# GCN layer and low-rank FFN on one core: the preamble in another order, the first two tiles in column halves

## What was changed

The change rewrites what comes before the third tile. On VectorE the tables of the first four tiles' neighbours are made ahead of the full ones, so that their four row gathers start together; x of tile 0 is loaded and measured earlier. For tile 0, dinv of the sources no longer goes through DRAM: it is picked by a transposed one-hot product on TensorE and a masked sum. Tiles 0 and 1 are normalised, mixed, transposed and split in two column halves, each half with its own semaphores. The low parts of the FFN weights come from TensorE, which subtracts the high parts with a negated identity, and ScalarE copies them out; VectorE did this before. GpSimd makes all eight low parts of W (before: six, and VectorE two), the first six in a row. The products of the FFN weights are spread between other work of TensorE, some of them into tile 0's product. The test of whether the fast path holds is summed on TensorE. The loop from tile 3 on is left as it was.

```diff
-    EARLY = ((18, 31, 31, 48, 48), (15, 21, 37, 46, 48), (10, 27, 30, 44, 48))
+    OPENING = (18, 33, 37, 41, 45)
+    EARLY = {1: (15, 31, 31, 48, 48), 2: (10, 27, 30, 44, 48)}
...
+            load_w(0)
+            sp.dma_start(u1_t, U1.rearrange("(k p) r -> p k r", p=P)).then_inc(u1_in, 16)
+            for k in range(1, 4):
                 load_w(k)
...
+            load_w(4)
+            load(0, 0)
+            load_w(5)
+            sp.dma_start(v2_t, V2.rearrange("(r p) n -> p r n", p=P)).then_inc(v2_in, 16)
+            for k in range(6, KC):
+                load_w(k)
...
             sp.wait_ge(slots_ps, 1)
-            for t in range(2):
-                load(0, t)
+            load(0, 1)
             sp.wait_ge(dinv_ready, 1)
...
+            sp.wait_ge(uv2_ps, 2)
+            sp.wait_ge(tables_ready, 2)
+            load(0, 2)
...
-            pool.wait_ge(digits_ready, 1)
-            for k in range(4):
+            pool.wait_ge(order_ready, 1)
+            for k in range(6):
                 split_low(k)
-            pool.wait_ge(slots_ps, 1)
-            pool.memset(in_tile[:, 0:2 * D].bitcast(F32), 0.0).then_inc(g_zero, 1)
-            pool.wait_ge(tables_ready, 1)
...
+                if in_halves(m, j):
+                    pool.wait_ge(nb_sum, t)
+                    for h, high, low in ((0, hi_half, lo_half), (1, gn_hi, gn_lo)):
+                        pool.wait_ge(high, t + 1)
+                        pool.tensor_tensor(gn_r[:, half(h)], gn_t[:, half(h)], gn_hi_t[:, half(h)].bitcast(F32),
+                                           ALU.subtract).then_inc(low, 1)
+                    return
...
+                    if isinstance(m, int) and number(m, j) == -2:
+                        pool.wait_ge(gn_lo, 1)
+                        for k in range(6, KC):
+                            split_low(k)
+                        return
...
+                        low_rows(0, 1)
+                        pool.wait_ge(tables_ready, 2)
+                        stage(1, 0)
+                        return
...
-            stage(0, 0)
-            pool.wait_ge(g_zero, 3)
-            gather_rows(0, 0)
-            for k in range(4, KC - 2):
-                split_low(k)
-            pool.wait_ge(g_rest_zero, 1)
-            gather_rows(0, 1)
+            pool.wait_ge(g_zero, 2)
+            for t in range(B):
+                gather_rows(0, t)
             pool.wait_ge(dinv_out, 16)
...
+                if isinstance(m, int) and number(m, j) == -2:
+                    own_rows(0, 0)
+                    high_rows(0, 0)
+                    first_layer_low()
+                    second_layer(0)
+                    return
...
+                    high_part(0, 0)
+                    second_layer_low(0)
+                    own_rows(0, 1)
+                    high_rows(0, 1)
+                    second_layer(1)
+                    second_layer_low(1)
+                    return
...
+            dve.memset(slots_t[:, 3 * NT:6 * HT], 0.0)
+
+            def measure(at, tile_t, j, h):
+                return dve.bn_stats(ln_st[:, at, h, :], tile_t[:, j, half(h)])
+
+            dve.wait_ge(faults_ps, 1)
+            chain(dve.tensor_reduce(verdict[:, :], faults_z, AX.X, ALU.add))
+            dve.tensor_scalar(over_i[:, :], verdict[:, :], float(N), 0.0, ALU.add, ALU.is_gt).then_inc(over_ready, 1)
+            dve.wait_ge(x_in[0], 16)
+            for h in range(2):
+                measure(1, x_t, 0, h)
...
+            def row_hots(pieces):
+                for q in pieces:
+                    cols = slice(q * DSHARE, (q + 1) * DSHARE)
+                    dve.tensor_tensor(row_hot[:, cols, :], rows_z[:, cols, None].to_broadcast([P, DSHARE, P]),
+                                      iota_16[:, None, :].to_broadcast([P, DSHARE, P]), ALU.is_equal).then_inc(row_ready, 1)
...
-                dve.tensor_tensor(w_lo[:, k, :], w_stage[:, k % WB, :], w_hi[:, k, :].bitcast(F32),
-                                  ALU.subtract).then_inc(w_lo_top, 1)
+            def nearest_tables():
+
+                dve.wait_ge(consts, 12)
+                dve.wait_ge(rows_ps, 1)
+                row_hots(range(0, 1))
+                dve.wait_ge(table_ps, 1)
+                dve.tensor_scalar(near_empty, table_z[:, 0:B, 2], 0.0, float(1 << 20), ALU.is_equal, ALU.mult)
+                chain(dve.tensor_copy(near, table_z[:, 0:B, :]))
+                dve.scalar_tensor_tensor(idx_dinv[:, :], table_z[:, 0:B, 1], float(NT), near[:, :, 0], ALU.mult,
+                                         ALU.add).then_inc(idx_ready, B)
+                chain(dve.scalar_tensor_tensor(from_z, table_z[:, 0:B, 0], float(P), near[:, :, 1], ALU.mult, ALU.add))
+                dve.tensor_tensor(idx_src[:, :], from_z, near_empty, ALU.add).then_inc(idx_ready, B)
+                dve.tensor_scalar(lo_hot, iota_1[:, :], near[:, 0, 1:2], 1.0, ALU.subtract, ALU.is_equal).then_inc(lo_ready, 1)
+                dve.tensor_scalar(hi_hot, iota_t[:, 0:NT], near[:, 0, 0:1], None, ALU.is_equal)
+                row_hots(range(1, DPIECES))
+                dve.tensor_copy(table, table_z)
+                dve.tensor_copy(nb_row[:, :], table_z[:, :, 2])
+                dve.wait_ge(deg_ps, 1)
+                chain(dve.tensor_scalar(deg[:, :].rearrange("p (h t) -> p h t", h=2),
+                                        deg_z.rearrange("p (t h) -> p h t", h=2), 2.0, None, ALU.add))
+                norms(2.0)
...
+                if isinstance(m, int) and t == 0:
+                    dve.tensor_scalar(x_sc[:, j, :], ln_y[:, 1:2], own_sc[:, 0:1], None, ALU.mult)
+                    dve.scalar_tensor_tensor(x_bi[:, j, :], ln_mv[:, 1, 0:1], own_bi[:, 0:1], ln_y[:, 1:2],
+                                             ALU.mult, ALU.mult).then_inc(x_coef, 1)
+                    dve.tensor_scalar(g_sc[:, j, :], ln_y[:, 2:3], 1.0 / ROOT ** 3, g_dinv[:, j:j + 1], ALU.mult,
+                                      ALU.mult).then_inc(g_coef, 1)
+                    return
...
+            def source_dinv():
+
+                dve.wait_ge(dinv_ps, 1)
+                chain(dve.tensor_tensor(picked, dinv_z, hi_hot, ALU.mult))
+                chain(dve.tensor_reduce(g_dinv[:, 0:1], picked, AX.X, ALU.add))
+
+            def first_low_rows():
+
+                for h, high, low in ((0, hi_half, lo_half), (1, gn_hi, gn_lo)):
+                    dve.wait_ge(high, 1)
+                    dve.tensor_tensor(gn_r[:, half(h)], gn_t[:, half(h)], gn_hi_t[:, half(h)].bitcast(F32),
+                                      ALU.subtract).then_inc(low, 1)
+
+            def first_spread():
+
+                dve.tensor_scalar(spread[:, 0, :], iota_1[:, :], nb_row[:, 0:1], None, ALU.is_equal).then_inc(spread_ready, 1)
...
+                if in_halves(m, j):
+                    dve.wait_ge(xs_ready, t + 1)
+                    wait(dve, yT_ps, t)
+                    if over:
+                        dve.wait_ge(o_used, t * CL + CL + 1)
+                    for h, summed, made in ((0, nb_half, y_half), (1, nb_sum, y_ready)):
+                        dve.wait_ge(summed, t + 1)
+                        dve.scalar_tensor_tensor(y_t[:, half(h)], ps_a[:, half(h)], dinv[:, t:t + 1], xs_t[:, half(h)], ALU.mult,
+                                                 ALU.add).then_inc(made, 1)
+                    return
...
+                    if isinstance(m, int) and number(m, j) == -2:
+                        neighbour_statistics(0, 0)
+                        source_dinv()
+                        coefs(m, j)
+                        row_coefs(0, 0)
+                        neighbour_rows(0, 0)
+                        first_spread()
+                        first_low_rows()
+                        return
                     if isinstance(m, int) and number(m, j) == -1:
-                        uv_low()
+                        if over:
+                            general(0, 0)
+                        mix(0, 0, over)
+                        dve.wait_ge(x_in[1], 16)
+                        measure(1, x_t, 1, 0)
+                        low_part(0, 0)
+                        measure(1, x_t, 1, 1)
+                        neighbour_statistics(0, 1)
+                        coefs(m, j)
+                        row_coefs(0, 1)
+                        neighbour_rows(0, 1)
+                        return
+                    if isinstance(m, int) and number(m, j) == 0:
+                        remaining_tables()
+                        dve.wait_ge(x_in[2], 16)
+                        for h in range(2):
+                            measure(1, x_t, 2, h)
+                        if over:
+                            general(0, 1)
+                        mix(0, 1, over)
+                        add_bias(0, 0, 0)
+                        low_part(0, 1)
+                        neighbour_statistics(0, 2)
+                        coefs(m, j)
+                        row_coefs(0, 2)
```

(150 more changed lines are left out.)

331 lines of the change are left out of this document (181 added, 150 removed).

## The computation

```python
def layer(x, src, dst, W, b, U1, V1, b1, U2, V2, b2):          # x: 10000 x 1024; 12500 edges, sorted by dst
    deg  = segment_sum(ones, dst); dinv = rsqrt(deg)            # 10000 of the edges are self-loops
    h    = layernorm(x) @ W                                     # W: 1024 x 1024
    x    = x + relu(segment_sum(h[src] * (dinv[src] * dinv[dst])[:, None], dst) + b)
    n    = layernorm(x)
    return x + gelu(n @ U1 @ V1 + b1) @ U2 @ V2 + b2            # U1 1024x256, V1 256x64, U2 64x256, V2 256x1024
```

## The kernel as it stood

| what | value |
|---|---|
| median of 3 runs | 1266.2 us (lowest 1264.6, highest 5160.2) |
| profiled execution | 1265.53 us, its span 1263.7 us |
| PE busy | 1227.2 us (97% of the span) |
| DVE busy | 1107.5 us (88%) |
| ACT, POOL busy | 678.8 us (54%), 764.0 us (60%) |
| granted TensorE clock over the span | 0.987 of full speed |
| chain that ended last | PE 94%, DVE 5% |
| its largest line | PE ps_z L1198, the product with W, 69% |

### Its profile

One profiled execution on the slowest core, in us unless ns is written; L12 is line 12 of the kernel. 1 busy time (PEld: TensorE's weight loads), 2 busy tenths in 40 slices (PEclk: granted clock), 3 DMA queues, 4 the chain that ended last, 5 costly groups with the idle time before them and its releaser, 6 DMA issues.

```text
span 1263.7 us, 21469 instructions
## 1 busy us (share of the span) xinstructions
PE 1227.2 (97%) x6386; PEld 1034.0 (82%) x6386; DVE 1107.5 (88%) x2949; ACT 678.8 (54%) x887; POOL 764.0 (60%) x587
## 2 busy tenths in 40 slices
PE   4699999999999999999999999999999999999997
PEld 3488888888888888888888888888888888888885
DVE  8978888888888888888888888888889888888875
ACT  3335555555555555555555555555555555555553
POOL 6556655566666665556666666655566666665541
PEclk9599999999999999999999999999999999999999
DMA  6212222222222222222222222222222222222101
GB/s 241 87 49 86 90 83 80 83 80 85 96 90 91 91 85 86 83 83 84 83 87 94 92 95 82 93 81 83 81 83 84 103 84 101 84 92 86 53 34 54
DMA packets 39991, 109.97 MB, mean 87 GB/s; under 512 B 12444, under 2 KB 13532, under 8 KB 39958
## 3 DMA queue, kind: packets, MB, share of 16 engines
q1 hardware_dynamic: 26054, 89.03, 19.2%
q0 software_dynamic: 13904, 20.55, 5.9%
HBM read 89.48 MB, written 41.00 MB: 103 GB/s over the span
## 4 chain that ended last, share of the span: by engine, by line
PE 94%; DVE 5%; issue 0%; ACT 0%; POOL 0%; DVEq 0%; ACTq 0%; POOLq 0%
PE ps_z L1198 69%; PE ps_q L1257 6%; PE ps_t L1209 6%; PE ps_t L1220 5%; PE ps_q L1266 3%; PE ps_a L1155 3%; PE ps_q L1267 3%; DVE in_tile L755 1%; DVE shared L789 0%; DVE shared L799 0%; DVE ln_st L834 0%; DVE ln_st L837 0%; DVE shared L759 0%; DVE shared L750 0%; DVE shared L1007 0%
## 5 line engine op out<-in xcount | busy, mean ns | idle before, releaser
L1198 PE MATMUL ps_z<-w_hi,yt_hi 128*128 128x512 f32 x1264 | 494.4, 391 | 2.4 <-DVE yt_lo L1000 2.4
L1198 PE MATMUL ps_z<-w_lo,yt_hi 128*128 128x512 f32 x1264 | 495.7, 392 | 0.0
L1198 PE MATMUL ps_z<-w_hi,yt_lo 128*128 128x512 f32 x1264 | 495.5, 392 | 0.0
L430 POOL TENSOR_TENSOR gn_r<-shared,in_tile 128x1024 fp32r<-128x1024 f32 x79 | 190.7, 2414 | 415.1 <-issue 302.4
L567 ACT CAST yt_hi<-ps_t 128x1024 fp32r<-128x1024 f32 x79 | 80.1, 1013 | 432.7 <-PE ps_t L1209 432.7
L1198 PEld LDWEIGHTS ps_z<-w_hi,yt_hi 128*128 128x128 f32 x1264 | 238.0, 188 | 55.0 <-DVE yt_lo L1000 2.8
L1198 PEld LDWEIGHTS ps_z<-w_lo,yt_hi 128*128 128x128 f32 x1264 | 238.2, 188 | 49.4
L1198 PEld LDWEIGHTS ps_z<-w_hi,yt_lo 128*128 128x128 f32 x1264 | 238.2, 188 | 47.2
L445 POOL TENSOR_TENSOR shared<-shared 128x1024 f32<-128x1024 f32 x78 | 187.7, 2406 | 9.4 <-ACT shared L572 9.4
L437 POOL TENSOR_TENSOR xt_r<-shared,xt_r 128x1024 fp32r<-128x1024 f32 x77 | 185.5, 2409 | 0.0
L994 DVE SCALAR_TENSOR_TENSOR shared<-ps_a,dinv,shared 128x1024 f32<-128x1024 f32 x79 | 101.4, 1284 | 53.2 <-PE ps_a L1155 53.2
(11 more groups left out here) (202 smaller groups left out, 1692.6 us busy)
## 6 DMA issues: line engine op xcount, KB each, us to landing
shared<-in_x SPq DMA_DIRECT2D x78, 512.0 KB, 3.2
out<-shared SPq DMA_DIRECT2D x78, 512.0 KB, 2.6
shared<-in_L_gnn_W SPq DMA_DIRECT2D x8, 512.0 KB, 4.2
shared<-in_x,idx_src POOLq DMA_INDIRECT x79, 3.5
g_dinv<-dinv_dram,idx_dinv POOLq DMA_INDIRECT x79, 2.7
shared<-in_L_ffn_U SPq DMA_DIRECT2D x1, 1024.0 KB, 7.2
shared<-in_L_ffn_V SPq DMA_DIRECT2D x1, 1024.0 KB, 10.4
shared<-in_L_gnn_b SPq DMA_DIRECT2D x1, 512.0 KB, 4.1
```

The lines of the kernel that those rows point to most:

```text
L430: pool.tensor_tensor(gn_r[:, :], gn_t, gn_hi_t.bitcast(F32), ALU.subtract).then_inc(gn_lo, 1)
L1198: mm = pe.matmul(ps_z[:, h * H2:(h + 1) * H2], y_part, w_part, start=(k == 0 and part == 0), stop=last)
```

## Forecast, written ahead of the run

TensorE, without a gap from the first product with W, was taken as the bound. Lead 2.0 + 5.2 + 2.3 + 5.8 - 2 = 13 us, less 2 and 4 given back, is 7: 1258.5 us, range 1251 to 1265.

## Timing with the edit

Change in run time: -0.56%.

The changed kernel takes 1258.3 us (median of 4 runs, 1257.93 to 1258.43), before 1265.6 us in the same comparison. The ratio is 0.9944, its 95% interval 0.9931 to 0.9956: 7.3 us less. The 1265.6 us are a median of four that counts one execution of 5160.2 us; 13 and 12 executions of the kernel before, timed beside later runs, gave 1265.5 and 1265.7 us. The spans of the two profiled executions differ by 7.2 us (1263.7 and 1256.5).

A forecast was written before the change was run, and what follows sets the result against it.

The forecast's parts named there:

- A one-column comparison: Beside GpSimd's subtractions for W, 2.22 us against neighbours of 0.25; placed before them, 2.0 us come off the path.
- The inverse root: Its first step, 5.43 us beside GpSimd's subtractions, comes after most of them: 5.2 us off the path.
- VectorE's two low parts of W: Before the first product, VectorE's two low parts of W move to GpSimd: 2.3 us off the path.
- From the rows to the first product: Chain from neighbour rows to first product with W: 11.8 us become about 6, by overlapping halves and less VectorE work.
- Two us added by the early tables, the pick of dinv and tile 0's measurement: Before the first product, these steps, the measurement now ahead of the slot copy, add some 2 us.
- Two us for the FFN products moved into tile 0: Products of the FFN weights now lie within tile 0's product and give back about 2 us.
- A stall of 4 us at tile 2's neighbour products: TensorE wants tile 2's neighbour rows 15 products into tile 1, before they are ready: a stall of 4 us.
- The forecast cause: Tile 2's coefficients follow tile 1's low part; with normalising, high rows and GpSimd's low rows, about 8 us in all.
- The way to the slower side: GpSimd's six low parts in a row hold up VectorE's tables and the gathers; the stall after tile 1 is deeper: 1270 us.

The follow-up runs named there:

- Five edits together: Changed kernel; bias addition, bias row's low part, tile 2's neighbour statistics earlier; its neighbour products 28 into tile 1; GpSimd's low part only 64 columns: 1255.4 us.

## Review

### Why the prediction came out right in its time, and where its steps were wrong

The forecast was 1258.5 us (range 1251 to 1265), from a first product 13 us earlier and 6 us given back. Measured were 1258.3 us, from 16.0 us and 8.7 us. Both sums were about 3 us too small, and the errors cancel: that the time fits to 0.2 us is luck.

- **Main cause of the outcome.** In the kernel before, TensorE has no gap from the first product with W on, so its start sets the end. It starts 16.0 us earlier (59.64 to 43.62 us); 7.35 us of this are left from tile 2 on, to the end. The largest part that a run shows by itself is the overlap of tile 0's two column halves, with the clock that comes with it: with the halves kept but joined, the first product started at 47.84 us and at half clock, and the kernel took 1263.3 us, 5.0 more. The rest of the lead (7.5 us until dinv, 3.1 more until the rows are normalised) is read from the two traces and follows the new order as a whole; the two pieces of it that were run by themselves, the root and the pick of dinv, gave no time alone.
- **A one-column comparison, forecast as 2.0 us less.** Right: it took 2.22 us beside GpSimd's subtractions and takes 0.15 us in the changed kernel, ahead of them.
- **The inverse root, forecast as 5.2 us off the path.** As an interval this was right: its first step took 5.43 us beside GpSimd's subtractions and takes 0.24 us in the changed kernel. As a gain of its own it was wrong: in the kernel before, with those subtractions moved away, the step took 0.24 us, dinv was ready 5.2 us earlier, and the kernel took 1265.4 us, as before. The subtractions then held another VectorE instruction for 3.19 us and the gather of dinv until 43.49 us. By these traces the gain needs the subtractions away from the root, from the coefficients and from the gathers together, which the change does: six of them lie before the gathers, two behind tile 0's rows. A run of the kernel before with all of this and nothing else was not made. The Trainium skill, SBUF — State Buffer, section "Who interferes with whom", says that VectorE and GpSimd share a pair of ports under an exclusive lock, and that a VectorE instruction with two SBUF inputs contends with a GpSimd instruction that reads SBUF. The trace agrees: the step of 5.43 us has two SBUF inputs, and it ended 0.1 us after the subtractions did. The hold was longer than one instruction of the other engine: the step is recorded from 32.59 us on and lasted through two subtractions (33.24 to 37.91 us). Why it did not end ahead of the first of them the records leave open; with no subtraction behind it, the same step, started at the same 32.59 us, was through in 0.24 us.
- **VectorE's two low parts of W, forecast as 2.3 us less.** Right as an interval: they took 2.35 us between dinv and the rows. Between these two points the lead grows by 3.1 us, since tile 0's measurement is gone from there too.
- **From the rows to the first product, forecast as 11.8 us shrinking to 6.** Nearly right: 6.5 us. With the halves joined this stretch took 10.7 us, so 4.2 us of the 5.4 go with the overlap, some 0.7 of them by the clock at the transposes. The other 1.2 are left by difference, and no run shows that they are the work taken off VectorE.
- **Two us added by the early tables, the pick of dinv and tile 0's measurement.** This is the term that was mis-sized in the first sum: the traces show no such cost. These steps fill time in which VectorE waited or did like work before, and dinv came 7.5 us earlier, 2.3 us of it ahead of the root, where the forecast (2.0 for the comparison, less these 2) had none. The pick itself was worth little: with dinv of tile 0 again stored and gathered, no difference at the first product can be told, and the time was the same, 1258.3 us.
- **Two us for the FFN products moved into tile 0.** They take 1.3 us there, and TensorE waits another 0.7 us for GpSimd's low rows of tile 1, yet the lead was 16.0 us before tile 0's product and 16.0 behind it. The missed term is the clock: before, the first products ran at half clock until 64 us (0.43 us each), with the change TensorE was granted full clock from 43 us on (0.23 us each), and the 2.2 us that this saves over eleven products pay for the moved work.
- **A stall of 4 us at tile 2's neighbour products.** This step named the wrong stop, and with 8.7 us lost from tile 1 on it was too small by more than half. TensorE stopped before that, 4.6 us in front of tile 1's seventh product, for a bias addition that VectorE does behind tile 2's coefficients. The forecast cause stood right behind it: with the bias addition moved forward, TensorE waited 5.9 us at the neighbour products, and the time was the same. With the bias addition moved forward, the neighbour products placed later and tile 3's x loaded earlier it waited 5.0 us at tile 2 instead, and about 1.1 us were gained. It is not one wait that gives back the lead. With TensorE early, tiles 1 and 2 are paced by VectorE, ScalarE and GpSimd one after the other, and VectorE takes them in a fixed order. Five edits together, one of which leaves out most of a GpSimd subtraction, brought the time to 1255.4 us, 2.9 of the 8.7 us. Where the other 5.8 could be had is open: the last of these traces points to the residual of tile 0, which VectorE waits for ahead of tile 2's low part, and this was not tried.
- **The half clock behind the stall cost nothing here.** With unused products in the wait the clock stayed full from 60 to 75 us and the kernel took 1258.3 us, since the work behind waited for other engines either way. At the first product it did cost: with the halves joined eleven products ran at half clock, and tile 1's last product was 6.3 us late where the first of tile 0 had been 4.2.
- **The way to the slower side, six subtractions of GpSimd in a row that hold up the tables and the gathers, did not come.** They ended at 22.96 us, and the first row gather was issued at 25.88 us, as soon as its indices were there.

### What to carry to other kernels

In a pipeline bound by one engine, price a change of the preamble as a lead at that engine's first long stretch, and then follow the other engines until the steady state: a lead is kept only as far as they can keep up, and the lost part shows as a wait whose name changes when one moves it. A hold between two engines that share something is worth its length only if what follows it in both queues is free too; look at what the freed instruction releases and what the other engine does next. Cutting the first tile in halves, so that four engines overlap on it, was worth 5.0 us here, a part of it because TensorE then started at full clock; a shorter way for one small value was worth nothing.

### What the runs showed of the hardware that was not expected

- With GpSimd's subtractions moved behind the root, a VectorE instruction on two columns (128x2, one SBUF input) took 3.19 us while GpSimd subtracted 128x1024 tiles, and 0.17 us without them; size does not protect an instruction from the hold.
- In the other direction, in the kernel before, GpSimd's copies of one column took 1.2 to 1.5 us each beside VectorE's 128x1280 comparisons of fp16 from SBUF (26 to 32 us), and 0.2 us later in the same trace.
- In the changed kernel, after a wait of 4.6 us, TensorE was granted half its clock for about 5.7 us (64.5 to 70.2 us), and 19 unused products in the wait kept it at full clock.
